# Reordered loads and a reordered start of a two-layer cross-attention kernel on eight cores

## The chip, the cores and the metric

One Trainium2 chip, all 8 of its cores (two dies of four). Each core runs the same program on its own 4 of the 32 batches; nothing is exchanged. The metric is the device time of one execution in microseconds, that of the slowest core. Engines in the rows: PE is TensorE, PEld its weight loads, DVE VectorE, ACT ScalarE, POOL GpSimd, SP SyncE (SPq: its queue, which issues transfers).

## The reference, cut to what matters

Two layers follow each other. The first, for each batch of 128 channels and 512 positions:

```python
x_q = einsum('oc,bcn->bno', w_qk, y);  x_k = einsum('oc,bcn->bon', w_qk, x)
x_v = einsum('oc,bcn->bon', w_v, x) + b_v
attention = softmax(einsum('bnc,bcm->bnm', x_q, x_k), axis=-1)
attention = attention / (1e-07 + attention.sum(axis=1, keepdims=True))
x_r = einsum('bcn,bnm->bcm', x_v, attention)
x = x + relu(einsum('oc,bcn->bon', w_t, x - x_r) + b_t)
```

Here y is the context. The second layer is attention with 32 query heads on 8 key heads of 16 columns, of the result x (128 rows of 512) on the same context, with a mask that is added (all zeros in these inputs), then an output projection, the residual and a layer norm:

```python
q = x @ Wq + bq;  k = ctx @ Wk + bk;  v = ctx @ Wv + bv
out = softmax(q @ k.T * 0.25 + mask) @ v @ Wo + bo
x = layernorm(out + x) * gamma + beta
```

## The kernel before, in words

Everything is float32. Each operand of a large product is split into a high part (rounded to the fast matmul format fp32r) and a low part (the rest), and a product is three matmuls: high by high, high by low, low by high. The splits run on ScalarE (names ending in `_high`), VectorE (`_low`) and, from batch 1 on, GpSimd (`split_x`, `split_y`).

Layer 0 takes few weights. `gram` (L570) makes w_qk.T @ w_qk from the Gram weights, VectorE splits it (`gram_split`, L1218 and L1220). `z_project(b)` (L586 to L588) multiplies it with x, so that `energy(b, n)` (L612 to L614, n = 0..3, 128 rows each) is only y times z. `fold_weights` (L576, L577) makes w_t @ w_v and the folded bias; `fold_copy`, `fold_high` and `fold_split` (L1232 to L1242) copy and split it, and with b_t it becomes the operand of `tva_project(b, k)` (L599 to L602, k = 0..3). Then come `energy_max` (L1280) on VectorE, `exp_energy` (L978) and `tva_raw` (L985) on ScalarE, `scale_values` (L480) on GpSimd, `attend(b, h)` (L625) on TensorE, and `layer0_out(b)` (L1294 to L1303) on VectorE, which writes x of the second layer.

Layer 1: `k_project(u)` and `v_project(u)` (L633 to L635) make keys and values of a pair u of batches from the transposed context `et`, split by `ctx_high` (L990) and `ctx_low` (L1312); `q_project` (L663 to L665) makes queries; `max_scores` (L681) and `score_max` (L1350) find the maxima; `scores`, `values`, `out_project` and the layer norm follow.

Every engine has one list of steps, written out by hand at the end of its block, and works strictly in that order; semaphores join the lists. What matters for the change:

- SP issues all loads in the order of L396 to L416: x of batches 0 and 1, all layer 0 weights in one transfer (257 KB), b_t broadcast to 128 rows (64 KB), the constants (73.5 KB), y of batch 0, the transposed context `et` of pair 0 (512 KB), the masks (256 KB), x of batch 2, transposed x of pair 0 (512 KB), y of batch 1, transposed x of pair 1, Wkv (512 KB), x of batch 3, Wq (1024 KB), Wo (1024 KB, L329), `et` of pair 1 (L308), y of batches 3 and 2, the mask flag, the rows of the end (768 KB). Each x or y is 256 KB. The x and y buffers are double, so x of batch b waits for the split of x of batch b-2, and likewise y; `et` of pair 1 waits for `ctx_low(0)`.
- ScalarE, L1086 to L1113: `x_high(0)` (L956), `y_high(0)`, `fold_high`, `ctx_high(0)`, `z_high(0)`, `z_high(1)` (L965), `sum_masks` (L1075), seven `tva_raw`, four `exp_energy` of batch 0, those of batch 1, `query_weights_high` (L1080, rounds Wq), `out_weights_high` (L1084, rounds Wo), `z_high(2)`, `z_high(3)`, `k_high(0)`.
- VectorE, L1440 to L1467: `x_low(0)`, the splits of Gram and fold, `z_low` (L1275) of batches 0 and 1, `ctx_low(0)`, the maxima, `mark_masks` (L1266), `kv_weights` (L1253 and L1255), `layer0_out(0)`, `z_low(2)`, `query_weights_low` (L1259, tiny, and L1261), `layer0_out(1)`, `z_low(3)`, `k_low(0)`.
- TensorE, L791 to L830: `gram`, `fold_weights`, `z_project(0)`, `z_project(1)`, seven `tva_project`, `energy(0, ..)`, `energy(1, ..)`, `attend(0, ..)`, `z_project(2)`, `attend(1, ..)`, `z_project(3)`, `k_project(0)`, `v_project(0)`, the energies of batches 2 and 3, `q_project`, then a read of a flag (is any mask not zero?) and a branch, and the first `max_scores`.
- GpSimd, L530 to L546: the constant ones, `split_x(1)`, `split_y(1)` (L470, L473), `split_x(2)`, `scale_values(0)`, `split_x(3)`, `scale_values(1)`, `split_y(2)`, `split_y(3)`, then work of layer 1.

Results of TensorE go to eight banks, planned in the order of use over two rings of four (L75 to L90). In the ring of the projections `k0` takes the bank of `z2`, so `k_project(0)` waits for `z_low(2)`; `v0` takes that of `b10`, so `v_project(0)` waits for `layer0_out(1)`; `en21` takes that of `z3`. Bank 7 is the last of the other ring and isn't used in the first 40 us.

Of the kernel before, what the change touches and what calls it, by code (L numbers as in the profile page):

```python
# [45 lines left out]
BW = P + 2  # L46
GRAM_BANK, SETUP_BANK = 3, 2

# [55 lines left out]
def build_xattn(nc, x, ctx, xT, ctxT, mask, w0, b_t, Wq, Wkv, Wo, end_rows, consts, out):  # L104
    es = ExitStack()
    with es:
# [3 lines left out]
        def semaphore(name):  # L110
# [112 lines left out]
            for n in ("x_in", "y_in", "kstack_in", "maxrow_in", "values_in", "stored"))  # L223
        qstack_in = {b: [semaphore(f"qstack_in{b}{p}") for p in range(HP)] for b in set(STACKED)}
        xt_in, et_in = ([semaphore(f"{n}{u}") for u in range(U)] for n in ("xt_in", "et_in"))
        (mask_in, cst_in, w0_in, bt_in, wkv_in, wq_in, wo_in, rows_in, flags_in, one_ready, v2_ones, qstack_zeros,
         gram_ps, gram_high, gram_ready, vt_bias_ps, cw_copied, cw_high, cw_ready, bias_split, bias_ready,
         end_bias_split, end_bias_ready, wkv_high, wkv_ready, wq_high, wq_ready, wo_high, wo_ready, masks_summed,
         flag_marks, flag_ready) = (semaphore(n) for n in (
             "mask_in", "constants_in", "layer0_weights_in", "bt_in", "wkv_in", "wq_in", "wo_in", "rows_in",  # L230
             "flags_in", "one_ready", "v2_ones", "qstack_zeros", "gram_ps", "gram_high", "gram_ready", "vt_bias_ps",
# [60 lines left out]
        def _(sp):  # L292
# [5 lines left out]
            def load_y(b):  # L298
                wait(sp, "y_split", b - 2)
                sp.dma_start(ys[:, b % 2], ctx[b]).then_inc(y_in[b], 16)  # L300
# [8 lines left out]

            def load_layer0_weights():  # L310
                sp.dma_start(w0_s, w0).then_inc(w0_in, 16)

            def load_constants():
                sp.dma_start(cst[:], consts).then_inc(cst_in, 16)
# [4 lines left out]
            def load_masks():  # L319
                sp.dma_start(mk[:], mask.rearrange("b o l s -> l (b o) s")).then_inc(mask_in, 16)  # L320
# [76 lines left out]
            load_x(1)  # L397
            load_layer0_weights()
            load_bias()
            load_constants()  # L400
            load_y(0)
            load_et(0)
            load_masks()
            load_x(2)
            load_xt(0)
            load_y(1)
            load_xt(1)
            load_kv_weights()
            load_x(3)
            load_query_weights()  # L410
            load_out_weights()
            load_et(1)
            load_y(3)
            load_y(2)
            gather_flags()
# [148 lines left out]
        def _(pe):  # L564
            mm = nc.tensor.matmul

            def gram():

                pe.wait_ge(w0_in, 16)
                mm(banks[:, GRAM_BANK, 0:P], wqk_s, wqk_s, start=True, stop=True).then_inc(gram_ps, 1)  # L570

            def fold_weights():

                pe.wait_ge(w0_in, 16)
                pe.wait_ge(cst_in, 16)
                mm(banks[:, SETUP_BANK, 0:P], wv_s, wtT_s, start=True, stop=True)  # L576
                mm(banks[:, SETUP_BANK, P:2 * P], b0_s.broadcast_to([P, P]), wtT_s, start=True, stop=True  # L577
                   ).then_inc(vt_bias_ps, 1)
# [198 lines left out]
            def out_project_halves(b):  # L777
# [7 lines left out]
                for o, c in halves:  # L785
# [3 lines left out]
                    last.then_inc(half_done, 1)  # L789

            gram()  # L791
            fold_weights()
            z_project(0)
            z_project(1)
            tva_project(0, 0)
            tva_project(0, 1)
# [148 lines left out]
        def _(act):  # L945
# [122 lines left out]
            def centre(b):  # L1068
                wait(act, "moments", b, 0)
                activation(rows[:, b], tile(f"wo{b}"), ident_f, bias=root[:, b, 0:1]).then_inc(sem["centred"], 1)  # L1070

            def sum_masks():

                act.wait_ge(mask_in, 16)
                activation(mask_scratch, mk[:].rearrange("p b s -> p (b s)"), ACT.Abs, accum_out=mask_sums[:]  # L1075
                           ).then_inc(masks_summed, 1)
# [5 lines left out]
            def out_weights_high():  # L1082
                act.wait_ge(wo_in, 16)
                activation(wo_h[:], stage_o, copy_f).then_inc(wo_high, 1)  # L1084

            warm_exp()  # L1086
            x_high(0)
            y_high(0)
            fold_high()
            ctx_high(0)  # L1090
            z_high(0)
            z_high(1)
            sum_masks()
            tva_raw(0, 0)
# [4 lines left out]
            tva_raw(1, 1)  # L1099
            tva_raw(1, 2)  # L1100
            exp_energy(0, 0)
            exp_energy(0, 1)
# [5 lines left out]
            exp_energy(1, 2)  # L1108
            exp_energy(1, 3)
            query_weights_high()  # L1110
            out_weights_high()
# [95 lines left out]
        def _(dve):  # L1207
# [3 lines left out]
            def setup_ones():  # L1211
                nc.vector.memset(cb_s[:, ONE:ONE + 1], 1.0)
                nc.vector.memset(cb_s[:, ONE + 1:ONE + 2], 0.0)
                nc.vector.memset(mean_64[:].bitcast(F32), 1.0 / 64)

# [35 lines left out]
            def kv_weights():  # L1251
                dve.wait_ge(wkv_in, 16)
                cp(wkv_h[:], stage_kv).then_inc(wkv_high, 1)  # L1253
                dve.wait_ge(wkv_high, 1)
                tt(wkv_l[:], stage_kv, wkv_h[:].bitcast(F32), ALU.subtract).then_inc(wkv_ready, 1)  # L1255
# [185 lines left out]
            x_low(0)  # L1441
            gram_split()
            fold_copy()
            y_low(0)
            fold_split()
            z_low(0)
            z_low(1)
            ctx_low(0)
            selectors()
# [8 lines left out]
            energy_max(1, 3)  # L1458
            mark_masks()
            row_inverse(1)  # L1460
            kv_weights()
            layer0_out(0)
            z_low(2)
            query_weights_low()
# [126 lines left out]
```

## Time and profile before

| | us |
|---|---|
| median of 3 runs | 142.12 (141.16 to 143.11) |
| the profiled execution | 142.22 |
| its span on the slowest core (core 2) | 140.4 |
| spans of the other cores | 134.0 to 139.4 |
| PE, DVE, ACT, POOL busy on core 2 | 116.3, 90.2, 65.6, 49.9 |
| loaded from memory in each core | 8.27 MB |

The span runs from the first to the last instruction of a core; what lies around it is 1.8 us. Times of rows are us from the start of the core's span. In lists in order of time a row has its start, its duration, the engine, the line of the kernel, the operation with output and inputs, and in square brackets the idle time of the engine before it and what ended that.

### The profile page before, as it was taken

The numbers are of one execution on the slowest core, as the hardware profiler recorded it, in microseconds if no ns is written. First come the engines' busy times: TensorE is split into PE (matmuls) and PEld (weight loads), VectorE is DVE, ScalarE is ACT, GpSimd is POOL, SyncE is SP. The second block draws the span as 40 slices with busy tenths as digits, with TensorE's granted clock in tenths as the row PEclk, the third lists the DMA queues.
The fourth block names the chain that finished last, engine by engine and source line by source line (L and its number), as shares of the span: only waits on it lengthen the run. The fifth ranks groups of instructions, "written<-read, shape, count | busy, mean of one in ns | idle before, by whom it ended". The sixth has DMA issues, their size and how long they took to land.

```text
span 140.4 us, 2153 instructions; the slowest of 8 cores (134.0 to 140.4 us)
## 1 busy us (share of the span) xinstructions
PE 116.3 (83%) x731; PEld 92.0 (65%) x731; DVE 90.2 (64%) x183; ACT 65.6 (47%) x141; POOL 49.9 (35%) x46
## 2 busy tenths in 40 slices
PE   0239979997699649999999999999989899899930
PEld 0137958995688538789976696874767546438920
DVE  0219878779969945699979137578797663201572
ACT  4118786763079501463059644753210395881400
POOL 8910089708989900015003703500003220030550
PEclk9999999999779975899999999999955999999998
DMA  4789999971000430086000010024287004101004
GB/s 119 134 267 322 264 307 312 312 282 42 2 0 2 103 73 1 0 194 146 10 0 9 5 37 0 2 50 99 61 192 153 0 2 159 40 7 37 0 0 149
DMA packets 8381, 13.68 MB, mean 97 GB/s; under 512 B 1200, under 2 KB 4656, under 8 KB 8112
## 3 DMA queue, kind: packets, MB, share of 16 engines
q1 hardware_dynamic: 8368, 13.52, 35.2%
q8 instruction: 7, 0.11, 0.4%
q14 instruction: 6, 0.05, 0.1%
HBM read 8.27 MB, written 1.05 MB: 66 GB/s over the span
## 4 chain that ended last, share of the span: by engine, by line
PE 55%; DMA 15%; DVE 12%; issue 7%; SPq 4%; ACT 4%; DVEq 0%; ACTq 0%
DMA prob<-in_Wo 13%; PE banks L721 6%; PE banks L625 5%; PE banks L733 5%; PE banks L709 5%; PE banks L663 4%; PE banks L681 4%; PE banks L664 3%; PE banks L665 3%; DVE maxima L1350 3%; PE banks L769 2%; DMA xs<-in_x 2%; PE banks L770 2%; SPq L304 2%; PE banks L612 2%
## 5 line engine op out<-in xcount | busy, mean ns | idle before, releaser
L1350 DVE TENSOR_REDUCE maxima<-banks 128x4 f32<-128x512 f32 x32 | 20.2, 685 | 5.4 <-PE banks L681 5.2
L1043 ACT ACTIVATE prob<-banks 128x512 f32<-128x512 f32 x32 | 17.1, 604 | 10.1 <-PE banks L709 10.1
L514 POOL TENSOR_TENSOR atl<-at,ath 128x128 fp32r<-128x128 f32 (+1 forms) x7 | 5.6, 812 | 36.2 <-ACT ath L1066 36.2
L625 PE MATMUL banks<-ta,att 128*128 128x130 f32 x128 | 15.4, 277 | 0.0
L625 PEld LDWEIGHTS banks<-ta,att 128*128 128x128 f32 x128 | 14.8, 190 | 0.5 <-POOL ta L480 0.2
L1280 DVE TENSOR_REDUCE negmax<-banks 128x1 f32<-128x512 f32 x16 | 11.0, 691 | 3.2 <-PE banks L614 3.2
L978 ACT ACTIVATE att<-banks,negmax 128x512 f32<-128x512 f32 x16 | 11.0, 689 | 2.8 <-DVE negmax L1280 2.6
L709 PE MATMUL banks<-qstack,kstack 128*128 128x512 f32 x32 | 11.4, 434 | 0.7 <-ACT rows L1070 0.5
L681 PE MATMUL banks<-kph,qh 32*128 32x256 f32 x64 | 8.3, 348 | 4.0 <-issue 3.2
L663 PE MATMUL banks<-x2h,wq_h 128*128 128x256 f32 x32 | 10.6, 331 | 0.2 <-DVE x2l L1308 0.2
L681 PEld LDWEIGHTS banks<-kph,qh 32*128 32x128 f32 x64 | 5.1, 198 | 8.5 <-issue 6.2
L1033 ACT ACTIVATE qh<-banks,bq_s 128x256 fp32r<-128x256 f32 x8 | 3.8, 475 | 14.0 <-PE banks L665 13.9
L480 POOL TENSOR_TENSOR ta<-ta,rowinv 128x520 f32<-128x520 f32 x4 | 4.9, 1237 | 14.8 <-ACT ta L985 13.9
L664 PE MATMUL banks<-x2l,wq_h 128*128 128x256 f32 x32 | 9.9, 311 | 0.0
L665 PE MATMUL banks<-x2h,wq_l 128*128 128x256 f32 x32 | 9.9, 308 | 0.0
L733 PEld LDWEIGHTS banks<-cst,sides 128*128 128x128 f32 x64 | 7.6, 191 | 2.8 <-ACT sides L1049 2.5
L1377 DVE RECIPROCAL dinv<-banks 128x32 f32<-128x32 f32 x4 | 1.4, 359 | 11.3 <-PE banks L733 11.3
L470 POOL TENSOR_TENSOR yh<-ys,one 128x512 fp32r<-128x512 f32 x3 | 3.1, 1039 | 15.1 <-DMA ys<-in_ctx 15.1
L721 PE MATMUL banks<-prob,v 128*32 128x512 f32 x64 | 8.2, 602 | 0.3 <-issue 0.3
L733 PE MATMUL banks<-cst,sides 128*128 128x4 f32 x64 | 7.8, 252 | 0.0
L663 PEld LDWEIGHTS banks<-x2h,wq_h 128*128 128x128 f32 x32 | 6.9, 217 | 1.4 <-DVE x2l L1308 0.6
L709 PEld LDWEIGHTS banks<-qstack,kstack 128*128 128x128 f32 x32 | 5.5, 188 | 3.3 <-issue 1.3
(151 smaller groups left out, 300.4 us busy)
## 6 DMA issues: line engine op xcount, KB each, us to landing
qstack<-qh SPq DMA_DIRECT2D x12, 128.0 KB, 2.4
xs<-in_x SPq DMA_DIRECT2D x4, 256.0 KB, 6.2
ys<-in_ctx SPq DMA_DIRECT2D x4, 256.0 KB, 11.0
et<-in_ctx_turned SPq DMA_DIRECT2D x2, 512.0 KB, 11.4
x<-in_x_turned SPq DMA_DIRECT2D x2, 512.0 KB, 11.0
rows<-in_Wq SPq DMA_DIRECT2D x1, 1024.0 KB, 14.5
prob<-in_Wo SPq DMA_DIRECT2D x1, 1024.0 KB, 17.7
end_b<-in_end_rows SPq DMA_DIRECT2D x1, 768.0 KB, 8.6
```

What stands on the lines that cost most here:

```text
L625: last = mm(o, att[:, b % 2, n, bass.ts(2 * h + half, P)], ta[:, b % 2, n, 0:BW], start=n == 0, stop=n == KC - 1)
L663: mm(o, wq_h[:, k, g], x2h[:, k], start=k == 0, stop=False)
L664: mm(o, wq_h[:, k, g], x2l[:, k], start=False, stop=False)
L665: last = mm(o, wq_l[:, k, g], x2h[:, k], start=False, stop=k == KC - 1)
L681: last = mm(tile(name)[:, 2 * P * half:2 * P * (half + 1)], qh[r, b % 2, c // 2 * 2 + half], kph[r, b % 2], start=half == 0, stop=half == ...
L709: last = mm(tile(name), kstack[:, b % 2, 2 * p + odd], qstack[:, b % 2, p], start=True, stop=not masked)
L721: last = mm(banks[32 * p:32 * p + 32, PLAN[name][0]], v2[:, b % 2, 2 * p + odd], prob[:, 2 * p + odd], start=True, stop=True, tile_positio ...
L733: last = mm(tile(f"dn{b}")[:, c:c + HP], sides[:, odd, bass.ts(g, P)], pick, start=True, stop=True)
L978: activation(att[:, b % 2, n], tile(f"en{b}{n}"), exp_f, bias=negmax[:, b % 2, n:n + 1], accum_out=rowsum[:, b % 2, n:n + 1]).then_inc(sem ...
L1043: activation(prob[:, 2 * p + odd], tile(f"st{b}{kv}"), exp_f).then_inc(sem["prob_done"], 1)
L1280: red(negmax[:, b % 2, n:n + 1], tile(f"en{b}{n}"), AX.X, ALU.max, negate=True).then_inc(sem["negmax_done"], 1)
L1350: red(maxima[:, b % 2, 0, :, p, g:g + 2].rearrange("x o g -> x g o"), tile(f"mx{b}{t}").rearrange("x (g o s) -> x g o s", g=2, o=2), AX.X, ...
```

## The change

The load of the layer 0 weights is cut in two: the Gram weights (64 KB) are issued by ScalarE as its first step, the rest (193 KB) by SP, with a semaphore for each. The other loads of SP come in a new order: the constants before b_t; then y of batches 0 and 1, `et` of pair 0, x of batch 2, Wkv, transposed x of pair 0, the masks, x of batch 3, y of batch 2, Wq, transposed x of pair 1, y of batch 3, Wo, `et` of pair 1, the flag, the rows.

TensorE gets products of a constant with itself into bank 7 that nobody reads (128x128 by 128x512): seven before Gram, two behind it, four before the first `tva_project`. The fold comes behind `z_project(0)`. ScalarE and VectorE follow this order (`y_high(0)` and `y_low(0)` come behind z of batch 1), `ctx_high(0)` moves behind the `tva_raw`, `ctx_low(0)` and `mark_masks` move to `layer0_out(0)`, `sum_masks` behind the exponentials of batch 1, and the rounding of Wkv goes from VectorE to ScalarE.

```diff
-GRAM_BANK, SETUP_BANK = 3, 2
+GRAM_BANK, SETUP_BANK, IDLE_BANK = 3, 2, 7
@@ SP @@
-            def load_layer0_weights():
-                sp.dma_start(w0_s, w0).then_inc(w0_in, 16)
+            def load_fold_weights():
+                sp.dma_start(w0_s[:, W0_V:W0_ALL], w0[:, W0_V:W0_ALL]).then_inc(fold_in, 16)
             load_x(0)
             load_x(1)
-            load_layer0_weights()
+            load_fold_weights()
+            load_constants()
             load_bias()
-            load_constants()
             load_y(0)
+            load_y(1)
             load_et(0)
+            load_x(2)
+            load_kv_weights()
+            load_xt(0)
             load_masks()
-            load_x(2)
-            load_xt(0)
-            load_y(1)
+            load_x(3)
+            load_y(2)
+            load_query_weights()
             load_xt(1)
-            load_kv_weights()
-            load_x(3)
-            load_query_weights()
+            load_y(3)
             load_out_weights()
             load_et(1)
-            load_y(3)
-            load_y(2)
             gather_flags()
             load_rows()
@@ TensorE @@
+            def keep_clock(n):
+                for i in range(n):
+                    mm(banks[:, IDLE_BANK], mean_64[:], mean_64[:, 0:1].broadcast_to([P, N]), start=True, stop=True)
             def fold_weights():
-                pe.wait_ge(w0_in, 16)
+                pe.wait_ge(fold_in, 16)
                 pe.wait_ge(cst_in, 16)
+            pe.wait_ge(ones_set, 1)
+            keep_clock(7)
             gram()
+            keep_clock(2)
+            z_project(0)
             fold_weights()
-            z_project(0)
             z_project(1)
+            keep_clock(4)
             tva_project(0, 0)
@@ ScalarE @@
+            def load_gram_weights():
+                act.dma_start(w0_s[:, 0:W0_V], w0[:, 0:W0_V]).then_inc(w0_in, 16)
+            def kv_weights_high():
+                act.wait_ge(wkv_in, 16)
+                activation(wkv_h[:], stage_kv, copy_f).then_inc(wkv_high, 1)
+            load_gram_weights()
             warm_exp()
             x_high(0)
+            z_high(0)
+            fold_high()
+            z_high(1)
             y_high(0)
-            fold_high()
-            ctx_high(0)
-            z_high(0)
-            z_high(1)
-            sum_masks()
             tva_raw(0, 0)
...
             tva_raw(1, 2)
+            ctx_high(0)
             exp_energy(0, 0)
...
             exp_energy(1, 3)
+            kv_weights_high()
+            sum_masks()
             query_weights_high()
             out_weights_high()
             z_high(2)
@@ VectorE @@
-                nc.vector.memset(mean_64[:].bitcast(F32), 1.0 / 64)
+                nc.vector.memset(mean_64[:].bitcast(F32), 1.0 / 64).then_inc(ones_set, 1)
             def kv_weights():
-                dve.wait_ge(wkv_in, 16)
-                cp(wkv_h[:], stage_kv).then_inc(wkv_high, 1)
                 dve.wait_ge(wkv_high, 1)
             gram_split()
+            z_low(0)
             fold_copy()
+            fold_split()
+            z_low(1)
             y_low(0)
-            fold_split()
-            z_low(0)
-            z_low(1)
-            ctx_low(0)
             selectors()
...
             energy_max(1, 3)
-            mark_masks()
             row_inverse(1)
+            ctx_low(0)
             kv_weights()
             layer0_out(0)
+            mark_masks()
             z_low(2)
```

## Rows read from the trace of the kernel before

**Rows 1.** Spans and mean granted TensorE clock, cores 1 and 2.

```profile
core 1: 139.4 us, clock 0.947
core 2: 140.4 us, clock 0.935
```

**Rows 2.** Chain that ended last, core 2, by time: start us, us, what.

```profile
11.67 17.73 DMA prob<-in_Wo
...
31.24 0.59 ACT zh L965
...
36.34 0.39 PE banks L633
...
39.22 0.43 PE banks L613
...
51.17 0.80 PE banks L681 x4
```

**Rows 3.** ScalarE of core 2 in order of time, two rows.

```profile
3.77 0.63 ACT L956 ACTIVATE xh<-xs 128x512 fp32r<-128x512 f32 x1 [1.54 <-DMA xs<-in_x]
...
29.43 1.91 ACT L1084 ACTIVATE wo_h<-prob 128x2048 fp32r<-128x2048 f32 x1 [1.82 <-DMA prob<-in_Wo]
```

**Rows 4.** VectorE of core 2 in order of time, around 32 us.

```profile
31.86 0.69 DVE L1275 TENSOR_TENSOR zl<-banks,zh 128x512 fp32r<-128x512 f32 x1 [1.17 <-ACT zh L965]
32.46 0.70 DVE L1259 TENSOR_SCALAR bq_s<-cst 128x4 f32<-128x4 f32 x1
```

**Rows 5.** Windows, core 2: length, busy us per engine, clock, DMA share, GB/s.

```profile
4.00:8.00 4.00, 0.79 (x2) 0.50 (x2) 1.28 (x3) 0.40 (x1) 3.25 (x3) 1.00 0.69 109
25.00:30.00 5.00, 5.00 (x44) 4.86 (x43) 4.40 (x10) 2.92 (x4) 2.43 (x2) 1.00 1.02 334
36.00:40.00 4.00, 3.66 (x16) 3.37 (x17) 2.99 (x7) 1.11 (x3) 3.49 (x4) 0.62 0.01 2
```

**Rows 6.** SP's queue of core 2: issues of Wo and of the second et.

```profile
11.67 0.65 SPq L329 DMA_DIRECT2D prob<-in_Wo  x1
15.53 0.33 SPq L308 DMA_DIRECT2D et<-in_ctx_turned  x1
```

**Rows 7.** Transfers by kind on core 2: count, KB each, median us to landing.

```profile
kstack<-kph SPq DMA_DIRECT2D x12, 64.0 KB, 2.1
```

**Rows 8.** TensorE of core 2 in order of time, rows with idle time or a start.

```profile
5.92 0.79 PE L570 MATMUL banks<-att 128*128 128x128 f32 x2 [5.92 <-DMA att<-in_layer_weights]
...
9.27 0.76 PE L576 MATMUL banks<-att 128*128 128x128 f32 x2 [2.55 <-DMA cst<-in_constants]
...
12.81 0.46 PE L599 MATMUL banks<-cb_hl,mean 128*128 128x258 f32 x1
...
20.34 0.47 PE L612 MATMUL banks<-zh,yh 128*128 128x512 f32 x1 [0.98 <-issue]
...
32.69 0.35 PE L633 MATMUL banks<-x2h,wkv_h 128*128 128x256 f32 x1 [0.20 <-DVE zl L1275]
...
36.34 0.39 PE L633 MATMUL banks<-x2h,wkv_h 128*128 128x256 f32 x1 [1.99 <-DVE ta L1299]
```

**Rows 9.** GpSimd of core 2: its first work on y of batch 1.

```profile
17.85 1.04 POOL L470 TENSOR_TENSOR yh<-ys,one 128x512 fp32r<-128x512 f32 x1 [10.47 <-DMA ys<-in_ctx]
```

**Rows 10.** The two et transfers of core 2: from issue to landing.

```profile
DMA to landing us min/median/max: 7.7/11.4/15.2
```

**Rows 11.** VectorE of core 5: the same tiny step.

```profile
32.58 0.16 DVE L1259 TENSOR_SCALAR bq_s<-cst 128x4 f32<-128x4 f32 x1
```

**Rows 12.** TensorE of core 1: start of `v_project(0)` and of the first maxima.

```profile
37.24 0.39 PE L633 MATMUL banks<-x2h,wkv_h 128*128 128x256 f32 x1 [0.87 <-DVE ta L1299]
...
50.00 0.79 PE L681 MATMUL banks<-kph,qh 32*128 32x256 f32 x4 [2.46 <-issue]
```

**Rows 13.** Window of core 1, columns as in rows 5.

```profile
36.00:40.00 4.00, 3.13 (x21) 2.44 (x20) 3.90 (x11) 1.44 (x3) 3.92 (x3) 1.00 0.01 2
```

More of the change, by code:

```diff
@@ L225, in build_xattn @@
         xt_in, et_in = ([semaphore(f"{n}{u}") for u in range(U)] for n in ("xt_in", "et_in"))
-        (mask_in, cst_in, w0_in, bt_in, wkv_in, wq_in, wo_in, rows_in, flags_in, one_ready, v2_ones, qstack_zeros,
+        (ones_set, mask_in, cst_in, w0_in, fold_in, bt_in, wkv_in, wq_in, wo_in, rows_in, flags_in, one_ready, v2_ones, qstack_zeros,
          gram_ps, gram_high, gram_ready, vt_bias_ps, cw_copied, cw_high, cw_ready, bias_split, bias_ready,
@@ L229, in build_xattn @@
          flag_marks, flag_ready) = (semaphore(n) for n in (
-             "mask_in", "constants_in", "layer0_weights_in", "bt_in", "wkv_in", "wq_in", "wo_in", "rows_in",
+             "ones_set", "mask_in", "constants_in", "gram_weights_in", "fold_weights_in", "bt_in", "wkv_in", "wq_in", "wo_in", "rows_in",
              "flags_in", "one_ready", "v2_ones", "qstack_zeros", "gram_ps", "gram_high", "gram_ready", "vt_bias_ps",
```

## The prediction

> **What bounds the kernel now.** I read the spans of the cores first [rows 1]. The profiled execution took 142.22 us with a slowest core of 140.4, so 1.82 us lie around the span. It is 0.1 us above the median of the runs shown (142.12). Core 2 is slowest, core 1 is 1.0 us behind it.
>
> Next comes the chain of waits of core 2 [rows 2]. From 11.67 us it is one transfer for 17.73 us, the output weights Wo. ScalarE rounds them (L1084) ahead of `z_high(2)`, so z of batch 2 is rounded only at 31.24, and the chain runs on over VectorE to `v_project(0)` at 36.34 and to the first maxima at 51.17. ScalarE's row shows the stall [rows 3]: it stood idle 1.82 us, until Wo had landed. VectorE's rows show who waits for that [rows 4]: `z_low(2)` began after 1.17 us of idle time, released by ScalarE, so VectorE had been free since 30.69. Behind `z_low(2)` stand `query_weights_low` and `layer0_out(1)`, which frees the bank of `v_project(0)`. After 30 us the kernel follows Wo by a hair over 1 us.
>
> The windows show why Wo is late [rows 5]: the 16 DMA engines are full in 25 to 30 us (share 1.02, 334 GB/s). SP's queue is served about in order, so a landing follows from the bytes ahead of it. Between 4 and 8 us there is a hole, 109 GB/s.
>
> **The change part by part.** *Gram.* Its 64 KB are issued by ScalarE at about 0.75 us, which stands idle until 3.77 anyway (1.54 us behind its table load [rows 3]); so I cost the issue at nothing, and without that cover at 0.65 at most, as L329 takes on SP [rows 6]. No row shows 64 KB alone on a second queue: a 64 KB copy late in the kernel took 2.1 us [rows 7], and now the weights arrive at 5.92 [rows 8]. So 2.9 to 5.9; I take 4, nearer to the small copy, since only x stands beside it. The seven idle products run from the memset of their operand at about 1.1 us; 512 columns at the low clock take 0.43 (L613 [rows 2]), so 3.0, until 4.1. Gram starts at 4.1 in place of 5.92. The two idle products behind it (0.86) stand beside VectorE's split of Gram; if not fully, they cost up to 0.86 of z of batch 0, which has over 2 us of play.
>
> *Fold.* It waits for the constants, which now stop it until 9.27 [rows 8]. They move ahead of b_t, right behind the weights: 6.2 to 9.3. I take 7.2, between, because the hole of rows 5 begins in these small transfers. From the fold to the first `tva_project` are 3.54 us now (9.27 to 12.81 [rows 8]) through VectorE's copies and splits; that stays, so 10.7, a gain of 2.1. The four idle products before it (0.9 us at full clock, 1.7 at the low one) and z of batch 1 (3 x 0.43) lie beside those 3.54 us; with the fold itself (some 1.2) they exceed them by 0.7 at worst and by nothing at best. I take 0.3.
>
> *y of batch 1* has 1536 KB less ahead of it. GpSimd waits 10.47 us for it, until 17.85 [rows 9]. At 334 GB/s it lands 4.7 us sooner, near 13, and is split 2.5 us later as now, near 15.6. TensorE wants it near 17 then; its 0.98 us before 20.34 [rows 8] go. The front gains 2.1 + 1.0 − 0.3 = 2.8 us; bounds 0.7 (the constants as late as now, the idle products uncovered, the y stall kept in part) and 4.1 (constants at 6.2). What is late next in the front is exp and maximum, as now.
>
> *Wkv, masks.* VectorE's cast of Wkv goes to ScalarE and stands there beside `ctx_low(0)` on VectorE, which is of about the same length; ScalarE has its idle time before L1084 as cover, which without it would cost the two moved pieces in full, some 1.9 us. I take zero, within 0.5 either way. The mask flag and with it the end rows are issued later on SP's queue, behind the second et that now waits for the late `ctx_low(0)`; TensorE reads the flag only shortly ahead of 51.17, and the end rows are wanted later still.
>
> *Wo.* This decides. y of batches 2 and 3 move ahead of it: 6794 KB up to its end in place of 6282. SP issues it later too, since y of batch 3 waits for GpSimd's split of batch 1 (near 15.6), but 5.5 MB are queued by then, of which some 3.4 are moved, so the engines don't run dry. What lands with 6794 KB up to its end is in the trace: the second et has exactly these and was issued at 15.53 and took 15.2 [rows 6, 10], so 30.73, against 11.67 + 17.73 = 29.40. That is 1.3 us. From bytes, 0.524 MB at 334 GB/s, it is 1.6. I take 1.3. `z_high(2)` then starts at 31.24 + 1.3 = 32.5 and `z_low(2)` at 33.2. The whole gain of the front ends in ScalarE's wait at L1084, which grows from 1.82 to 3 us and more.
>
> The Trainium skill (DMA: Bandwidth & Descriptors, "Issuing engines are not separate DMA queues") says that transfers started by different engines interleave on the same 16 DMA engines. No row before shows a second issuing engine; by the rule the ScalarE queue takes nothing off Wo, and were it a road of its own for its 64 KB, Wo would land 0.2 us sooner.
>
> *Behind `z_low(2)`.* GpSimd will have split y of batches 2 and 3. The tiny L1259 took 0.70 on core 2 beside GpSimd [rows 4] and 0.16 on core 5 [rows 11], so 0.5 comes back. Core 2: 140.4 + 1.3 − 0.5 = 141.2. Core 1 by the same sum 140.2.
>
> *The clock.* TensorE began k of batches 0 and 1 at 32.69 after 0.20 us of idle time [rows 8]. Now it has ended z of batch 3 at 32.5 − 2.8 = 29.7 and k waits for `z_low(2)` until 34.0: 4.3 us idle. On core 2 the 1.99 us before `v_project(0)` [rows 8] were followed by a granted clock of 0.62 in 36 to 40 [rows 5]; core 1 with 0.87 idle [rows 12] kept 1.00 [rows 13]. From `v_project(0)` to the first maxima core 2 took 51.17 − 36.34 = 14.8, core 1 50.00 − 37.24 = 12.8 [rows 2, 12]. So running there at 1.2 GHz costs 2.1 us. Core 2 pays that already; core 1 would pay 0 to 2.1, up to 142.3, as the clock may be back by `v_project(0)`, k's twelve products being ahead of it. I put the slowest core midway between 141.2 and 142.3, 141.7. With 1.82 that is 143.5, and by the median of the runs 0.1 less: **143.4 us**.
>
> **The rivals.** *Wo lands sooner (the faster side).* If the hole of 4 to 8 us belongs to the order of the small transfers and goes with it, the queue gains (334 − 109) x 4 = 0.90 MB, 2.7 us. Wo lands 1.4 us sooner than now and L1259 gives 0.5: 142.1 − 1.9 = 140.2. It decides from 0.8 us of hole recovered, where Wo's 1.3 and the 0.5 cancel. For it: the hole stands just where the small transfers are served. Against: they are all still sent.
>
> *The front bounds.* If Wo didn't hold `z_high(2)`, the 2.8 would arrive: 139.3, or below with L1259's 0.5, 138.8. Against: 1.82 us of idle time at L1084 now, with Wo still ahead in ScalarE's list.
>
> *The clock everywhere (slower).* Core 1 pays 2.1, Wo takes 1.6, and L1259 gives nothing: 139.4 + 3.7 + 1.82 = 144.9; with the idle products' 0.3 and some spread between the cores 145.3. The Trainium skill (TensorE: Matmul & The Clock Gate, "Why this matters for your kernels") warns of long idle gaps between bursts of matmuls, behind which the clock is halved. The trace agrees: 0.62 behind 1.99 us of idle time [rows 5, 8].
>
> *The early arrivals don't come.* Gram waits with x, the constants stay at 9.3: the front gains 0.7. Wo binds all the same: 143.4.
>
> **How the numbers follow.** Forecast 50%, early arrivals missing 8%, Wo sooner 20%, front bounds 7%, clock everywhere 15%. A change of 2% (below 139.3 or above 145.0) is about what a measurement of this kernel can tell from none. Below lie most of the second rival and a little of the first, 8%; above the larger part of the third and a tail of the forecast, 12%; 80% between. The range 140.3 to 145.0 leaves out about half of the first rival, the second, and the upper part of the third.
>
> **What would show it.** Right: Gram by 5 us, the first `tva_project` near 10.7, no idle time at 20.34's energy; then ScalarE idle for over 3 us before L1084's rounding, Wo at 30.5 to 31.2 on core 2, `z_high(2)` past 32, TensorE idle over 3 us before `k_project(0)` and a clock near half behind it. Wrong: `z_high(2)` before 31.2, or no idle time before `k_project(0)`.

## The result, and the profile after

The changed kernel takes 142.96 us (median of 13 runs, 141.57 to 149.95), the kernel before in the same rounds 142.01 us (13 runs, 139.86 to 144.51). The ratio is 1.0116, with a 95% interval from 1.0074 to 1.0159: slower by a good per cent, and within the 2% that stood for "same". In some executions, whatever the kernel, the cores of one die run at a lower granted clock and the time is longer; the ratios leave these out (here the one of 149.95 us), and the profiled executions of experiments 2 and 4 and of the first kernel of experiment 8 are mild cases of it, so single starts in them are to be read with care. The profiled execution took 143.39 us with a slowest span of 141.6, so 1.8 us lie around it, as before.

Spans and mean granted clock of three cores:

```profile
core 1: 137.3 us, clock 0.958
core 6: 141.6 us, clock 0.923
core 7: 141.5 us, clock 0.923
```

Cores 0 to 5 ended between 137.3 and 139.0. The slowest is now core 6. Its chain of waits, in order of time (start, us, what):

```profile
0.74 3.39 DMA xs<-in_x
4.15 0.64 ACT xh L965
...
17.88 12.99 DMA prob<-in_Wo
31.01 1.71 issue
33.33 0.69 DVE zl L1291
34.09 2.19 DVE wq_l L1277
...
52.22 0.79 PE banks L686 x4
```

It is the chain of [rows 2], with Wo landing 1.5 us later (17.88 + 12.99 = 30.87 in place of 29.40). The front of the kernel is faster all the same. TensorE of core 6, each row with the idle time before it:

```profile
1.12 3.35 PE L575 MATMUL banks<-mean 128*128 128x512 f32 x7 [1.12 <-DVE mean L1232]
4.37 0.80 PE L570 MATMUL banks<-att 128*128 128x128 f32 x2
...
10.73 0.39 PE L604 MATMUL banks<-cb_hl,mean 128*128 128x258 f32 x1 [1.08 <-DVE cw_l L1260]
...
26.03 4.07 PE L630 MATMUL banks<-ta,att 128*128 128x130 f32 x32 [0.51 <-POOL ta L480]
...
30.39 0.40 PE L593 MATMUL banks<-xh,gram_l 128*128 128x512 f32 x1
34.16 0.36 PE L638 MATMUL banks<-x2h,wkv_h 128*128 128x256 f32 x1 [3.38 <-DVE zl L1291]
...
37.27 0.58 PE L638 MATMUL banks<-x2h,wkv_h 128*128 128x256 f32 x1 [0.52 <-DVE ta L1315]
...
52.22 0.79 PE L686 MATMUL banks<-kph,qh 32*128 32x256 f32 x4 [3.05 <-issue]
```

Against [rows 8], Gram (L570) starts at 4.37 and the first `tva_project` (L604) at 10.73. z of batch 3 ends at 30.8. Then TensorE stands for 3.38 us. ScalarE and VectorE of the same core say why:

```profile
22.69 1.05 ACT L1086 ACTIVATE wkv_h<-prob 128x1024 fp32r<-128x1024 f32 x1
...
25.61 1.91 ACT L1096 ACTIVATE wq_h<-rows 128x2048 fp32r<-128x2048 f32 x1 [1.26 <-DMA rows<-in_Wq]
30.90 1.91 ACT L1100 ACTIVATE wo_h<-prob 128x2048 fp32r<-128x2048 f32 x1 [3.38 <-DMA prob<-in_Wo]
```

```profile
22.92 2.14 DVE L1328 TENSOR_TENSOR x2l<-et,x2h 128x1024 fp32r<-128x1024 f32 x1
24.98 2.07 DVE L1271 TENSOR_TENSOR wkv_l<-prob,wkv_h 128x1024 fp32r<-128x1024 f32 x1
...
33.33 0.69 DVE L1291 TENSOR_TENSOR zl<-banks,zh 128x512 fp32r<-128x512 f32 x1 [3.41 <-ACT zh L974]
33.94 0.16 DVE L1275 TENSOR_SCALAR bq_s<-cst 128x4 f32<-128x4 f32 x1
34.00 2.28 DVE L1277 SCALAR_TENSOR_TENSOR wq_l<-rows,wq_h 128x2048 fp32r<-128x2048 f32 x1
```

ScalarE's idle time for Wo grew from 1.82 us on core 2 [rows 3], 1.60 on core 6, to 3.38 on core 6. The three engines wait the same 3.4 us for one transfer, in which everything won in the front is gone. (L1259 and L1084 of before are L1275 and L1100 now.)

The windows show the clock. Core 6, then core 1; the columns are the stretch, its length, busy us of PE, PEld, DVE, ACT and POOL, the granted clock, DMA share and GB/s:

```profile
36.00:40.00 4.00, 3.48 (x17) 3.19 (x16) 3.35 (x10) 0.47 (x1) 0.00 (x0) 0.50 0.00 0
```

```profile
36.00:40.00 4.00, 3.14 (x19) 2.85 (x20) 3.68 (x10) 1.34 (x3) 0.64 (x1) 1.00 0.00 0
```

A granted clock of 0.50 is 1.2 GHz. Cores 2, 6 and 7 have it over the whole stretch, cores 0, 3 and 5 show 0.83 to 0.89, and cores 1 and 4 keep 1.00. Core 6 needs 14.95 us from `v_project(0)` to the first maxima, core 1 12.8.

To compare runs I took the start of six steps on each core: Gram, the first `tva_project`, the first energy, `z_low(2)`, `v_project(0)` and the first maxima. Medians over the eight cores of one profiled execution each, us:

```
kernel                    Gram  tva    energy  z_low(2)  v_proj  maxima
before                    6.72  12.9   17.2    32.0      36.5    49.8
after                     4.48  10.6   14.1    33.3      37.2    50.5
after, Wo cast late       4.42  10.7   14.2    29.6      33.8    46.5
after, Wo loaded sooner   4.7   10.6   14.0    32.5      37.3    50.3
before, Wo cast late      6.3   13.1   16.9    31.5      36.0    49.1
after, no idle products   4.4   10.9   15.5    32.7      36.6    51.5
after, gap filled         4.3   10.3   13.8    33.1      37.0    49.8
after, other rows for b_t 4.4   10.9   14.3    30.9      35.0    47.6
```

From the first maxima to the end of the span the median of the cores is 87.6 to 88.5 us in all fourteen kernels (single cores 86.1 to 90.3). What differs between the kernels is decided before 50 us.

### The profile page after: what moved, and what is told of

It reads as the page before. It is cut to its first block, busy times and chain, and to the rows that moved or that the text cites. A ratio compares the mean times of both kernels' runs of the same rounds, so it can differ in the third digit from the quotient of the medians.

```text
span 141.6 us, 2180 instructions; the slowest of 8 cores (137.3 to 141.6 us)
## 1 busy us (share of the span) xinstructions
PE 121.9 (86%) x744; PEld 95.6 (68%) x744; DVE 92.3 (65%) x182; ACT 66.4 (47%) x142; POOL 50.6 (36%) x46
## 3 DMA queue, kind: packets, MB, share of 16 engines
HBM read 8.27 MB, written 1.05 MB: 66 GB/s over the span
## 4 chain that ended last, share of the span: by engine, by line
PE 56%; DVE 15%; DMA 12%; issue 7%; ACT 4%; SPq 4%; DVEq 0%; ACTq 0%
DMA prob<-in_Wo 9%; PE banks L726 6%; PE banks L630 5%; PE banks L738 5%; PE banks L714 4%; PE banks L668 4%; PE banks L686 4%; PE banks L669 3%; PE banks L670 3%; DVE maxima L1366 3%; DMA xs<-in_x 2%; SPq L300 2%; PE banks L774 2%; PE banks L775 2%; PE banks L638 2%
## 5 line engine op out<-in xcount | busy, mean ns | idle before, releaser
L630 PE MATMUL banks<-ta,att 128*128 128x130 f32 x128 | 15.7, 278 | 0.5 <-POOL ta L480 0.5
L630 PEld LDWEIGHTS banks<-ta,att 128*128 128x128 f32 x128 | 14.8, 190 | 1.3 <-POOL ta L480 0.9
L1296 DVE TENSOR_REDUCE negmax<-banks 128x1 f32<-128x512 f32 x16 | 10.7, 689 | 2.4 <-PE banks L619 2.2
L480 POOL TENSOR_TENSOR ta<-ta,rowinv 128x520 f32<-128x520 f32 x4 | 5.5, 1368 | 17.1 <-ACT ta L994 13.6
L668 PE MATMUL banks<-x2h,wq_h 128*128 128x256 f32 x32 | 10.6, 330 | 0.2 <-DVE x2l L1324 0.2
L638 PE MATMUL banks<-x2h,wkv_h 128*128 128x256 f32 x16 | 5.8, 362 | 3.9 <-DVE zl L1291 3.4
## 6 DMA issues: line engine op xcount, KB each, us to landing
x<-in_x_turned SPq DMA_DIRECT2D x2, 512.0 KB, 11.1
```

Of the source, the lines that this page charges most:

```text
L630: last = mm(o, att[:, b % 2, n, bass.ts(2 * h + half, P)], ta[:, b % 2, n, 0:BW], start=n == 0, stop=n == KC - 1)
L668: mm(o, wq_h[:, k, g], x2h[:, k], start=k == 0, stop=False)
L1296: red(negmax[:, b % 2, n:n + 1], tile(f"en{b}{n}"), AX.X, ALU.max, negate=True).then_inc(sem["negmax_done"], 1)
```

## The experiments

Each ratio is to the kernel before, run on the same chip in the same rounds.

**1. Wo's cast behind z of batch 2.** If the whole gain of the front is lost in ScalarE's list, moving the cast behind the steps that don't need it gives it back.

```diff
@@ ScalarE @@
             query_weights_high()
-            out_weights_high()
             z_high(2)
...
             k_high(0)
+            out_weights_high()
```

> The changed kernel with one step of ScalarE moved: the rounding of Wo behind z_high(2), z_high(3) and k_high(0). My theory (Wo's landing holds z_high(2), and with it all that follows): z_low(2) starts near 29.9 us in place of 33.3, the 3.4 us of idle time of VectorE go, TensorE's 2.8 to 4 us before k_project(0) shrink to under 1, its clock stays up in 36 to 40; ratio to the kernel before 0.965 to 0.98 (139 to 137 us). Rival (the front or a later stage bounds, and Wo only fills a gap): z_high(2) is sooner, but the ratio stays above 1.00. Rival (only the clock costs): ratio 0.99 to 1.00.

Measured 138.36 us, ratio 0.9725 (0.9656 to 0.9794). ScalarE of its slowest core, 3:

```profile
27.10 0.58 ACT L974 ACTIVATE zh<-banks 128x512 fp32r<-128x512 f32 x1
31.09 0.60 ACT L974 ACTIVATE zh<-banks 128x512 fp32r<-128x512 f32 x1 [3.41 <-PE banks L593]
...
33.07 1.91 ACT L1100 ACTIVATE wo_h<-prob 128x2048 fp32r<-128x2048 f32 x1
```

z of batch 2 is rounded at 27.10. Wo lands about as late as in the changed kernel (near 30.5 in the median) and is cast at 33.07 without a wait. One line moved is worth 4 us of the median first maxima (50.5 to 46.5) and 3.9% of the time, 1.0116 to 0.9725. That is more than 4 us, because the latest core gains most: 52.22 to 46.98. The granted clock in 36 to 40 is 1.00 on all eight cores here, so the 3.9% holds what the clock had cost too (experiment 6).

**2. The same move in the kernel before.**

```diff
@@ ScalarE, kernel before @@
             query_weights_high()
-            out_weights_high()
             z_high(2)
...
             k_high(0)
+            out_weights_high()
```

> The kernel before with the same single move of ScalarE (rounding of Wo behind k_high(0)). Theory: only the 0 to 1.2 us by which z_low(2) waited on the cores go, and the clock stays up on some; ratio 0.985 to 0.995. Rival (the move itself is the gain, the new order of loads gives nothing): the same ratio as the changed kernel with the move.

Measured 140.01 us, 0.9865 (0.9821 to 0.9908). So the kernel before paid 1.3% for having Wo's cast in this place, the changed one 3.9%. The move takes away the cast's own 1.91 us as well as the wait; no run tells the two apart. With the cast out of the way in both, the change itself is worth 1.4% (0.9725 against 0.9865, intervals apart). That is the front's gain, arrived.

**3. Wo loaded sooner.** The forecast put Wo's delay on the 512 KB of y moved ahead of it.

```diff
@@ SP, the order of the loads @@
-            load_y(2)
             load_query_weights()
             load_xt(1)
-            load_y(3)
             load_out_weights()
+            load_y(2)
+            load_y(3)
             load_et(1)
```

> The changed kernel with Wo's load ahead of y of batches 2 and 3, so 6282 KB up to its end as in the kernel before, in place of 6794. Theory (queue served by bytes): Wo lands 1.3 to 1.6 us sooner, 29.2 to 29.6, z_high(2) starts near 31.2; ratio to the kernel before 0.995 to 1.005 against 1.012. Rival (Wo's landing is set by how late SP issues it or by the slowest engines' lag): Wo lands at 30.5 or later and the ratio stays at 1.01.

Measured 143.81 us, 1.0093 (1.0052 to 1.0134), against 1.0116 for the change: no difference. This missed twice. Wo came only 0.8 us sooner (L1100 at 30.07 in the median in place of 30.86), so the other 0.5 us of its 1.3 has no cause shown. And the 0.8 bought nothing, since y of batches 2 and 3 now land late. GpSimd and then VectorE of core 0:

```profile
31.04 1.04 POOL L470 TENSOR_TENSOR yh<-ys,one 128x512 fp32r<-128x512 f32 x1 [5.67 <-DMA ys<-in_ctx]
...
34.53 3.19 POOL L473 TENSOR_TENSOR yl<-ys,yh 128x512 fp32r<-128x512 f32 x1
```

```profile
33.46 3.14 DVE L1277 SCALAR_TENSOR_TENSOR wq_l<-rows,wq_h 128x2048 fp32r<-128x2048 f32 x1
```

Here L1277 takes 3.14 us in place of 2.28, and `z_low(2)` to `v_project(0)` 4.8 us in the median in place of 3.9. GpSimd's split of y, which the change had brought out of this stretch, is back beside VectorE.

**4 and 5. Without the thirteen idle products**, in the changed kernel and in that of experiment 1.

```diff
@@ TensorE @@
-            keep_clock(7)
             gram()
-            keep_clock(2)
             z_project(0)
...
-            keep_clock(4)
             tva_project(0, 0)
```

> The changed kernel without its thirteen idle products. Theory (Wo binds, the front has 3 us of play): the front is later by 0.5 to 1.5 us at the first tva_project, the time is the same within 0.3 us, ratio 1.008 to 1.015. Rival (the idle products cost, by the peak load or the gaps they leave): ratio 1.00 or less. Rival (the front binds): ratio over 1.02.

> The version with Wo's rounding late, without the thirteen idle products. With Wo out of the way the front should show. Theory (the idle products end the low clock sooner): the first tva_project is 0.3 to 1.0 us later, the whole 0.3 to 1.0 us longer: ratio 0.975 to 0.982 against 0.9725. Rival (VectorE and GpSimd set the front, the products lie idle beside them): 0.970 to 0.975.

Measured 143.34 us, 1.0067 (1.0020 to 1.0115), and 138.36 us, 0.9783 (0.9691 to 0.9876). Each interval overlaps that of the kernel with the products (1.0116 and 0.9725). The first energy starts 1.4 us later without them in the one, 0.9 in the other, and `z_low(2)` no later (32.7 and 29.7 against 33.3 and 29.6). The first `tva_project` is only 0.3 us later in both, where 0.5 to 1.5 was expected for experiment 4, and 1.0067 lies just below the 1.008 to 1.015 expected. The 51.5 us of its first maxima in the table come from an execution with five of eight cores at 0.50 in 36 to 40. The products speed up the start; what they are worth at the end isn't resolved.

**6. The gap filled.** If the clock falls because TensorE stands before `k_project(0)`, idle products there must keep it up, with Wo as late as ever.

```diff
@@ TensorE @@
             z_project(3)
+            keep_clock(12)
             k_project(0)
```

> The changed kernel with twelve more idle products (2.8 us at full clock) between z_project(3) and k_project(0), where TensorE stands idle for 2 to 4 us. Theory (Wo's wait costs twice, by its length and by the clock behind it): the granted clock of 36 to 40 stays at 1.00 on all cores, the slowest core loses its 2.1 us between v_project(0) and the first maxima; ratio 0.995 to 1.005 against 1.012. Rival (the clock falls by something else than the idle time): clock 0.50 stays on some cores, ratio 1.01. If the products run past z_low(2), up to 0.5 us is lost.

Measured 141.43 us, 1.0016 (0.9979 to 1.0054). The granted clock in 36 to 40 is 1.00 on all eight cores. TensorE of the slowest core, 7:

```profile
29.91 2.78 PE L575 MATMUL banks<-mean 128*128 128x512 f32 x12
33.75 0.36 PE L638 MATMUL banks<-x2h,wkv_h 128*128 128x256 f32 x1 [1.05 <-DVE zl L1292]
...
36.85 0.39 PE L638 MATMUL banks<-x2h,wkv_h 128*128 128x256 f32 x1 [1.44 <-DVE ta L1316]
```

`z_low(2)` starts as late as before (33.1 in the median, 33.3 in the changed kernel). So of the changed kernel's time 1.0% (1.0116 to 1.0016), some 1.4 us, is the clock behind the wait, apart from the wait itself. The Trainium skill (TensorE: Matmul & The Clock Gate, "Why this matters for your kernels") asks for matmul bursts without long idle gaps between them; these windows agree, with one reserve, below.

**7. Other rows for b_t.** `load_bias` reads one row of 512 bytes for all 128 partitions. Here it reads as many bytes from 128 different rows, the first 512 bytes of each row of x, so this kernel leaves b_t out and adds something else.

```diff
@@ SP @@
             def load_bias():
-                sp.dma_start(cb_s[:, A0:CW], b_t.partition_broadcast(P)).then_inc(bt_in, 16)
+                sp.dma_start(cb_s[:, A0:CW], x[0][:, 0:P]).then_inc(bt_in, 16)
```

> The changed kernel, but the 64 KB of b_t are not broadcast from one 512-byte row: they are read as 128 different rows of 512 bytes (of x of batch 0, so the bias that is added is another). Theory of the hole at 5 to 8 us (51 to 137 GB/s in three windows): the broadcast of one row from all 16 engines makes it; then the hole is gone, y and Wo land 1 to 2.5 us sooner and the ratio is 0.99 to 1.00. Rival (small rows in general, or the start of the queue): the hole stays, Wo lands at 30.5 to 31.5, ratio 1.01.

Measured 139.90 us, 0.9941 (0.9890 to 0.9991), 1.7% below the change. Wo is cast from 28.44 in the median in place of 30.86. Stretches of core 4, first of the changed kernel, then of this one:

```profile
4.00:8.00 4.00, 3.39 (x14) 2.25 (x13) 1.79 (x5) 0.99 (x2) 3.25 (x3) 1.00 0.61 118
```

```profile
4.00:8.00 4.00, 3.29 (x9) 1.93 (x8) 1.18 (x3) 0.63 (x1) 3.10 (x3) 1.00 0.81 220
```

In medians over the cores, 4 to 8 us carries 141 GB/s in the changed kernel and 181 here. So a part of the hole of [rows 5] belongs to this one transfer of 64 KB. The rest stays: 181 is far from the 334 of a full stretch, and of that no run shows the cause. The granted clock in 36 to 40 is 1.00 on all eight cores here as well, so the 1.7% is Wo's 2.4 us and the clock together.

**8. The same bytes, same result.** b_t laid out 128 times in memory, read row by row, in the kernel before and in that of experiment 1.

```diff
             def load_bias():
-                sp.dma_start(cb_s[:, A0:CW], b_t.partition_broadcast(P)).then_inc(bt_in, 16)
+                sp.dma_start(cb_s[:, A0:CW], b_t).then_inc(bt_in, 16)
...
-        "in_b_t": np.asarray(L0_xattn_b_t),
+        "in_b_t": np.tile(np.asarray(L0_xattn_b_t), (P, 1)),
```

> The kernel before with b_t as 128 equal rows and no broadcast. Theory: the hole of 4 to 8 us goes here too; the constants and y of batch 0 land 1 to 2 us sooner, so the front and Wo both come sooner: ratio 0.983 to 0.990. Rival (the hole belongs to the changed order only): 0.998 to 1.002.

> Wo's rounding late, and b_t laid out in memory as 128 equal rows and read without a broadcast (same 64 KB, same result). Theory: both causes act on one wait. With Wo out of the way the sooner landing of Wo has no worth of its own; what is left of it is the front, where the bias arrives sooner, at most 0.5 us: ratio 0.967 to 0.973. Rival (two separate gains): 0.955 to 0.960.

Measured 140.53 us, 0.9851 (0.9793 to 0.9908), and 137.07 us, 0.9669 (0.9632 to 0.9705). In the kernel before, Wo's cast starts at 27.6 in the median in place of 29.6, and the first `tva_project` at 11.3 in place of 12.9; 4 to 8 us carries 217 GB/s in the median in place of 104. The second is the best kernel here, 3.3% below the kernel before and 4.4% below the changed one. Over experiment 1 alone its gain is small and the intervals overlap, since there Wo holds nobody; in the profiled executions the first maxima come 1.0 us sooner in the median (45.55 in place of 46.55).

**9. The next link.** With Wo out of the way, `query_weights_low` stands on VectorE ahead of `layer0_out(1)` and so of `v_project(0)`. To experiment 1 I added:

```diff
@@ VectorE @@
             z_low(2)
-            query_weights_low()
             layer0_out(1)
...
             k_low(0)
+            query_weights_low()
```

> The version with Wo's rounding late, and VectorE's query_weights_low (0.16 + 2.28 us) moved from ahead of layer0_out(1) to behind k_low(0). Theory: it stands on the path between z_low(2) and v_project(0), so v_project(0) starts up to 2.4 us sooner, and as VectorE has idle time ahead of the maxima of batch 2, 1 to 2 us of it reach the end: ratio 0.960 to 0.968. Rival (VectorE is the bound there whatever the order): 0.970 to 0.975.

Measured 138.59 us, 0.9761 (0.9681 to 0.9842): no gain over 0.9725, and a miss for the theory. `v_project(0)` starts 1.9 us sooner (31.9 in the median), the first maxima 0.6 (46.0). VectorE of core 6 in the two stretches between:

```profile
36.00:40.00 4.00, 3.37 (x14) 2.50 (x15) 3.87 (x9) 3.52 (x12) 3.86 (x4) 1.00 0.01 2
40.00:44.00 4.00, 3.47 (x27) 3.17 (x25) 4.00 (x5) 3.02 (x10) 4.00 (x2) 1.00 0.19 40
```

VectorE's figure is 3.87 and 4.00 of 4 us. On the same core of experiment 1 it is 3.75 and 4.00. So VectorE is full there with either order, and an order that lets TensorE go first takes no work off it. That this is what eats the 1.9 us is read from these windows; no run shows it by taking work away.

**10. Gram's weights on SP's queue**, behind x of batch 1, in the kernel of experiment 1.

```diff
@@ SP @@
             load_x(1)
+            sp.dma_start(w0_s[:, 0:W0_V], w0[:, 0:W0_V]).then_inc(w0_in, 16)
             load_fold_weights()
@@ ScalarE @@
-            load_gram_weights()
             warm_exp()
```

> Wo's rounding late, and the 64 KB of Gram weights issued by SP behind x of batch 1 in place of ScalarE. Theory (same 16 engines, only SP's issue order matters): Gram is 0.5 to 1.5 us later, but the first tva_project waits for the constants and bias, so it moves by at most 0.5 us: ratio 0.972 to 0.977 against 0.9725. Rival (the second queue is what brings the front's gain): the first tva_project over 1 us later, ratio 0.98 or more.

Measured 139.09 us, 0.9776 (0.9719 to 0.9833) against 0.9725 (0.9656 to 0.9794). Gram and the first `tva_project` start 0.3 us later in the median. The intervals overlap: the second issuing engine may be worth half a per cent, and no gain from it is shown.

**11. The old order of loads** in the kernel of experiment 1, but for `et` of pair 1, which stays behind y of batches 2 and 3, and for the Gram weights, which ScalarE still issues.

```diff
@@ SP, behind load_fold_weights() @@
-            load_constants()
             load_bias()
+            load_constants()
             load_y(0)
-            load_y(1)
             load_et(0)
+            load_masks()
             load_x(2)
-            load_kv_weights()
             load_xt(0)
-            load_masks()
+            load_y(1)
+            load_xt(1)
+            load_kv_weights()
             load_x(3)
-            load_y(2)
             load_query_weights()
-            load_xt(1)
-            load_y(3)
             load_out_weights()
+            load_y(2)
+            load_y(3)
             load_et(1)
```

> Wo's rounding late, with SP's transfers in the order of the kernel before (y of batches 2 and 3 behind Wo, Gram weights still from ScalarE). Theory (the new order brings the constants and y of batch 1 sooner, and this shows once Wo no longer holds z_high(2)): the stall ahead of energy(1, 0) is back, the fold is later, ratio 0.980 to 0.990 against 0.9725. Rival (the order is worth nothing even then): 0.970 to 0.976.

Measured 141.79 us, 0.9973 (0.9936 to 1.0010), slower than expected. Where Wo holds nobody the new order is worth 2.5% (0.9973 against 0.9725). That is more than the whole change brings over experiment 2, and this kernel is slower than experiment 2 too: the new lists of the engines with the old order of loads are worse than the old lists with it. TensorE of core 3, where the fold stands ahead of z of batch 1 and waits:

```profile
10.98 0.77 PE L581 MATMUL banks<-att 128*128 128x128 f32 x2 [2.58 <-DMA cst<-in_constants]
```

and GpSimd, to which y of batch 1 comes late:

```profile
20.24 1.04 POOL L470 TENSOR_TENSOR yh<-ys,one 128x512 fp32r<-128x512 f32 x1 [11.76 <-DMA ys<-in_ctx]
```

## Why the prediction came out as it did

It said 143.4 us, and 142.96 was measured. Its main line held: the front gains, and Wo takes it back at ScalarE's list. Several steps missed, partly against each other.

- *Gram and fold.* 4.1 and 10.7 forecast; 4.48 and 10.6 in the median. The idle products ahead of Gram took 3.35 us (3.0 forecast).
- *y of batch 1.* It landed much sooner than the 13 forecast: GpSimd splits it from 10.3 to 11.1 on cores 0 to 4, released by the transfer, and from 11.0 to 11.7 on cores 5 to 7, released by ScalarE's own split of y. But the forecast that the 0.98 us of idle time ahead of the energy at 20.34 would go missed. Another wait took its place, 0.60 to 0.81 us on all eight cores, for ScalarE's exponentials of batch 0. Core 2, the row to set beside the 20.34 of [rows 8]:

```profile
17.71 0.47 PE L617 MATMUL banks<-zh,yh 128*128 128x512 f32 x1 [0.75 <-ACT att L987]
```

- *The front.* 2.8 us forecast; this energy came 2.6 us sooner on core 2, in the median 3.6 (21.2 to 17.6), the first energy 3.1. So the sum held for core 2 with one of its terms, 1.0 for the y stall, mostly not there: luck.
- *Wkv and masks cost nothing.* Missed by about 1 us. Of the median 3.6 us, 2.55 were left at the end of z of batch 3 (33.35 to 30.80), and on core 2, of 2.6 us, 1.8 (32.49 to 30.70, 29.7 forecast). The medians lose it all between `z_project(2)` and `z_project(3)`, at `attend(1, ..)`. The moved `ctx_low(0)` takes 2.14 us beside GpSimd, and GpSimd's scaling 2.03 beside it, in place of 1.05 alone and 1.50 in the kernel before; the attention products wait for it (0.51, the row of L630) and then take 4.07 us in place of 3.73. It cost nothing in the end, as Wo came later still. GpSimd of core 6:

```profile
19.82 1.05 POOL L480 TENSOR_TENSOR ta<-ta,rowinv 128x520 f32<-128x520 f32 x1 [2.67 <-DVE rowinv L1301]
...
22.70 1.28 POOL L461 TENSOR_TENSOR xl<-xs,xh 128x512 fp32r<-128x512 f32 x1
23.94 2.03 POOL L480 TENSOR_TENSOR ta<-ta,rowinv 128x520 f32<-128x520 f32 x1
```

- *Wo.* 30.73 forecast for core 2, from 29.40. The eight cores cast it from 30.49 to 31.42, and core 2 is the latest of them, 0.7 us past the forecast and outside the 30.5 to 31.2 named as a sign. In the median the delay is 1.3 us, as forecast. The reason held only in part: the moved bytes account for 0.8 us of 1.3 (experiment 3). It isn't SP's later issue either: core 4 issued Wo at 14.91 and core 6 at 17.88, and it landed at 30.85 and 30.87.
- *L1259.* On core 2 0.16 in place of 0.70, as forecast. On core 1 it had taken 0.41, so only 0.25 came back there. Experiment 3 shows the cover that this rests on.
- *TensorE's idle time before k.* 4.3 forecast for core 2, 4.00 found there, 2.02 to 3.70 on the others, since z of batch 3 ended later.
- *The clock.* 2.1 us where it is low; core 6 lost 14.95 − 12.8 = 2.15 against core 1. Core 7 lost 1.7 and core 2 1.2, though all three show 0.50 over the whole of 36 to 40. Which core would be slowest missed: I had carried on core 2's time (141.2, it took 138.5) and core 1's (up to 142.3, it took 137.3 at full clock). Two others, 6 and 7, took 141.6 and 141.5. Forecast for the slowest was 141.7. This agreement has luck in it: how much a core's end scatters is as large as the term.
- *The rival "Wo lands sooner"* looked at the right place and at the wrong owner: other rows for b_t, which fill a part of the hole, are worth 1.7% (experiment 7). The order of the loads did not close it: with the one row as its source the stretch carries 104 GB/s in the median in the old order and 141 in the new. *The front bounds* was held unlikely by the trace of before, and its number came close with one line moved (experiment 1: 138.36; 138.8 to 139.3 stood in the rival).

## What to carry to other kernels

Before transfers are put in a new order, look at what stands on each engine's list behind the last one to land: a cast that waits for it holds all work behind it, wanted or not, and moving the cast here was worth 3.9%, where the change with the cast left in place cost 1.2%. When a front gets faster and a transfer binds behind it, the gain turns into idle time of TensorE, and the clock can make a loss of it; so the change and the list behind it are to be mended together. And where a stretch of the DMA queue moves few bytes, ask which source its packets read before asking for their place in the order.

## What the runs showed of the hardware

**One row read 128 times.** 64 KB from a single row of 512 bytes, read by all eight cores at once, cost 2.4 us of Wo's landing in the median, though they are 1% of the bytes queued. The loss isn't all in its own stretch. Between 4 and 8 us, 181 − 141 = 40 GB/s are missing, 0.16 MB or 0.5 us at 334 GB/s. Between 16 and 20 us the changed kernel moves 234 to 260 GB/s on the eight cores, experiment 7 308 to 351: some 1.0 us more, long after b_t has landed. The two kernels are not at the same transfer there. The DMA share is 0.92 in the median in the one and 1.02 in the other, so idle DMA engines are a part of this, and fewer bytes in the same busy time the rest. And at the end the queue runs out unevenly. Core 6 of the changed kernel:

```profile
28.00:29.00 1.00, 1.00 (x9) 0.96 (x9) 0.97 (x3) 0.00 (x0) 0.97 (x1) 1.00 0.74 295
29.00:30.00 1.00, 1.00 (x11) 1.00 (x11) 0.92 (x2) 0.00 (x0) 1.00 (x2) 1.00 0.33 135
30.00:31.00 1.00, 0.79 (x4) 0.31 (x3) 0.00 (x0) 0.10 (x1) 0.92 (x2) 1.00 0.14 57
```

Two thirds of the DMA engines' time is idle at 29 to 30, and Wo lands at 30.87 all the same, as if some engines were still behind with their part of it. That the slow row puts single engines behind, which then carry the delay on, would fit some of this; no run tells the engines apart, so it stays open.

**The same idle time, different clocks.** Before `k_project(0)` TensorE stood idle 3.38 us on core 6 and 2.75 on core 7, and both ran at 0.50 in 36 to 40; core 4 stood 2.98 us and core 1 2.02, and both kept 1.00, as did core 1 of experiment 7 behind 2.75 us. Cores 1 and 4 had even stood another 1.8 us ahead of `attend(1, ..)`. The length of the gap alone doesn't tell which core loses its clock.

**VectorE and GpSimd beside each other.** The split of 1024 columns takes VectorE 2.14 us where GpSimd works beside it and 1.22 in the kernel before, where GpSimd stood idle on core 2 until 17.85 [rows 9]. GpSimd's scaling takes 2.03 in place of 1.05.

```profile
14.29 1.22 DVE L1312 TENSOR_TENSOR x2l<-et,x2h 128x1024 fp32r<-128x1024 f32 x1
```

The rows of both engines on core 6, taken together, show turns. GpSimd's split of x ends at 22.70 + 1.28 = 23.98, VectorE's L1328 at 22.92 + 2.14 = 25.06, GpSimd's scaling at 23.94 + 2.03 = 25.97 and VectorE's L1271 at 24.98 + 2.07 = 27.05: one after the other, each somewhat less than its own undisturbed length behind the last (1.08 for 1.22, 0.91 for 1.05, 1.08 for 1.22), though each began while the other engine was still at work. The Trainium skill (SBUF — State Buffer, "🔬 SBUF: two separate sides") says that the two share a port pair, which one of them holds for a whole instruction while the other stands still; the trace agrees, with 0.9 to 1.1 us between these ends.
